# GpSimd reads its table of freed pairs once for two rounds of the ring, 16 registers at a time

**Profile.** How to read it: one execution, slowest core, us unless ns; L and a number is a source line. 1 busy time by engine, 2 the same in 40 slices (tenths; PEclk the granted TensorE clock), 3 DMA queues, 4 the chain that set the end, 5 groups by cost and what they waited for, 6 DMA issues and landing times.

```text
span 3957.4 us, 117111 instructions
## 1 busy us (share of the span) xinstructions
PE 3027.8 (77%) x29094; PEld 2268.8 (57%) x29094; DVE 2876.5 (73%) x10472; ACT 1544.5 (39%) x3818; POOL 2677.0 (68%) x2834
## 2 busy tenths in 40 slices
PE   5888116777776797777765898887898987889887
PEld 3444004555554475555544777776777776777775
DVE  9999215777776677777767777776777776788887
ACT  1000004666666246666652333332333332232322
POOL 5777765777776267777755777775676665677774
PEclk8777557999999899999996999999999999999998
DMA  3222127888888268888884444443444443444443
GB/s 73 56 55 53 31 86 233 236 235 237 237 236 201 80 188 236 235 237 235 237 175 127 121 125 123 121 125 109 119 124 120 122 119 99 113 118 117 115 115 103
DMA packets 386489, 576.46 MB, mean 146 GB/s; under 512 B 134783, under 2 KB 272434, under 8 KB 386164
## 3 DMA queue, kind: packets, MB, share of 16 engines
q0 software_dynamic: 155264, 442.19, 40.3%
q1 hardware_dynamic: 176106, 123.75, 10.7%
q10 hardware_dynamic: 54794, 6.81, 1.1%
HBM read 531.36 MB, written 41.07 MB: 145 GB/s over the span
## 4 chain that ended last, share of the span: by engine, by line
issue 20%; PE 18%; POOL 17%; DMA 13%; DVE 8%; DVEq 4%; ACT 1%; POOLq 1%; ACTq 1%; SPq 0%
POOL gring L685 7%; PE bank L1319 7%; POOL ht L653 6%; DMA ht<-kv_rows,src_i 5%; DMA gring<-h_rows,gidx 5%; POOL gring L653 4%; PE bank L1270 3%; DMA gring<-kv_rows,src_i 3%; PE bank L1302 2%; DVE region L2022 2%; DVE rings L2015 2%; PE bank L1211 1%; PE bank L1232 1%; DVEq L2022 1%; DVEq L2015 1%
## 5 line engine op out<-in xcount | busy, mean ns | idle before, releaser
L685 POOL DMA_INDIRECT gring<-h_rows,gidx x1248 | 1203.3, 964 | 501.0 <-issue 372.9
L1319 PE MATMUL bank<-ht,rings 128*128 128x96 f32 x6192 | 860.7, 284 | 191.7 <-DVE region L2022 182.3
L1319 PEld LDWEIGHTS bank<-ht,rings 128*128 128x128 f32 x6192 | 769.0, 194 | 373.3 <-issue 319.3
L1401 ACT ACTIVATE rings<-rings 128x512 f32<-128x512 f32 x774 | 487.4, 630 | 1213.5 <-DVE rings L2015 1180.4
L2015 DVE TENSOR_TENSOR rings<-bank,gring 128x256 f32<-128x256 f32 x1548 | 652.1, 422 | 383.3 <-POOLq L666 243.6
L653 POOL DMA_INDIRECT gring<-kv_rows,src_i x512 | 488.9, 955 | 242.9 <-issue 139.2
L653 POOL DMA_INDIRECT ht<-kv_rows,src_i x512 | 488.7, 955 | 172.5 <-issue 133.3
L2022 DVE TENSOR_TENSOR region<-region,bank 128x192 f32 x1548 | 545.4, 352 | 34.2 <-PE bank L1319 14.5
L1440 ACT ACTIVATE ht<-ht,ntop 128x129 f32<-128x129 f32 x1024 | 413.1, 404 | 314.2 <-DVE ntop L1957 309.6
L633 POOL DMA_INDIRECT edge_records<-rings x416 | 410.8, 987 | 155.1 <-issue 152.4
L1957 DVE CUSTOM_DVE_ANT_0 ht<-bank,rings,ht 128x128 f32<-128x128 f32 x1024 | 356.8, 348 | 197.7 <-PE bank L1244 100.5
(11 more groups left out here) (319 smaller groups left out, 4232.2 us busy)
## 6 DMA issues: line engine op xcount, KB each, us to landing
rings<-node_in_window_T SPq DMA_DIRECT2D x256, 128.0 KB
rings<-edge_attr_T SPq DMA_DIRECT2D x1548, 16.0 KB
gring<-h_rows,gidx POOLq DMA_INDIRECT x1248
kv_rows<-rows SPq DMA_DIRECT2D x50, 258.0 KB, 2.4
ht<-h_rows SPq DMA_DIRECT2D x75, 128.0 KB
gring<-kv_rows,src_i POOLq DMA_INDIRECT x512
ht<-kv_rows,src_i POOLq DMA_INDIRECT x512
region<-edge_records SPq DMA_DIRECT2D x13, 576.0 KB, 6.8
```

The lines of the kernel that those rows point to most:

```text
L685: g.indirect_dma_start(out=gring_r[:, 2 * u + k, :], out_offset=None, in_=h_d[l], in_offset=bass.IndirectOffsetOnAxis(ap=gidx_r[:, half, 2 ...
L1319: ins = pe.matmul(b[:, (2 * k + c) * SEG:(2 * k + c + 1) * SEG], prod[:, slot % RL, (2 * k + c) * P:(2 * k + c + 1) * P], one, start=True, ...
L1401: act.activation(prod[:, slot % RL, :], prod[:, slot % RL, :], ACT.Relu).then_inc(s_msg, 1)
```

**Old kernel.**

| what | value |
|---|---|
| median of three runs | 3954.89 us |
| span of the profiled execution | 3957.4 us |
| TensorE matmul busy | 3027.8 us, 77% |
| VectorE busy | 2876.5 us, 73% |
| GpSimd busy | 2677.0 us, 68% |
| ScalarE busy | 1544.5 us, 39% |
| relational layers, first and last load of `free_t` | 2164.3 to 3892.4 us |

**Computes.**

```python
def _rgcn_layer(x, src, dst, edge_type, edge_attr, W, root, bias, nn_w, nn_b):
    edge_w = edge_attr @ nn_w.T + nn_b
    msg = relu(x[src] * edge_w)
    out = x @ root + bias
    for r in range(3):
        mask = edge_type == r
        m = where(mask[:, None], msg, 0.0)
        s = segment_sum(m, dst, num_segments=n)
        cnt = segment_sum(mask, dst, num_segments=n)
        out = out + (s / maximum(cnt, 1.0)[:, None]) @ W[r]
    return out

x = layernorm(x + attention_layers(x, ...))
h = x
for l in range(3):
    h = _rgcn_layer(h, src, dst, edge_type, edge_attr, W[l], root[l], bias[l], nn_w, nn_b)
x = layernorm(x + h)
```

**Change tried.** The number of registers goes from 8 to 16. In the even rounds after the first, GpSimd loads 16 entries of the table; in the odd rounds it loads none and uses the upper eight registers. Round 1, which follows the round that needs no table, loads its eight entries alone. Of the 25 loads of 8 registers in a layer this leaves one load of 8 and twelve of 16.

```diff
-            free_regs = [g.alloc_register(f"free{u}") for u in range(U)]
+            free_regs = [g.alloc_register(f"free{u}") for u in range(2 * U)]
...
                     if u == 0:
                         g.wait_ge(s_gi, l * GT + trip + 1)
-                        if not first:
-                            g.reg_load(free_regs, free_t[:, bass.ds(trip * U, U)])
+                        if half == 0 and not first:
+                            g.reg_load(free_regs, free_t[:, bass.ds(trip * U, 2 * U)])
+                        elif isinstance(trip, int) and trip == 1:
+                            g.reg_load(free_regs[U:2 * U], free_t[:, U:2 * U])
                     if not (first and u < LAND):
                         landed(0, (u - LAND) % U, trip if u >= LAND else trip - 1)
...
                     if not first:
-                        freed = g.snap(free_regs[u], min_val=1, max_val=RPAIRS) & FREEMASK
+                        freed = g.snap(free_regs[half * U + u], min_val=1, max_val=RPAIRS) & FREEMASK
                         g.wait_ge(s_prod, freed + l * RPAIRS)
                         g.wait_ge(s_sp, freed + l * RPAIRS)
```

**Outcome.** Run time stayed within half a per cent, up by 0.26%.

The change makes the kernel slightly slower. The median of seven runs is 3965.39 us (3957.84 to 3967.70), that of seven runs of the kernel before beside it 3952.68 us (3950.01 to 3955.63). The ratio is 1.0026, with a 95% interval of 1.0015 to 1.0037: about 10 us, and between 6 and 15.

What follows compares the result with a forecast made beforehand. GpSimd was taken to nearly set the pace in the three relational layers. Loads save about 1 us, shifts between rounds lie little on the path, and 1 us is added for longer pauses: 3956 us, within 3945 to 3966 us.

Steps and rivals of the forecast that it cites:

- a change of 1 us: Whole kernel: 1 us added to the time, because one long pause hurts slightly more than two short ones.
- The load's own time: GpSimd's sequencer: sixteen registers load in about 1.1 us, 40 us for 36; all loads 41.3 us instead of 42.5.
- the way to faster: Rounds without a load: sixteen load in about 0.57 us, signals pass 0.57 us earlier, 20 us less, 3935 us; faster 0.14.
- Odd rounds give nothing back: Odd rounds' start: the load ran under queued gathers, so starting 0.57 us earlier without it gives the gather nothing.
- The half microsecond more "still nearly fits": Even rounds' start: some 0.5 us more of load still nearly fits under the gathers already queued.
- GpSimd nearly sets the pace: Three relational layers: gathers busy 1203.3 us, VectorE idles 243.6 us for GpSimd's signal, so time on GpSimd could count.
- The ring of eight slots: Between GpSimd and VectorE: its eight slots even out signals that come later in one round and earlier in the next.
- A late landing signal evens out between rounds: Where VectorE waits for the signal: even rounds about 0.54 us later, odd ones 0.57 us earlier, evened out.

**Why the prediction was right in its range and wrong in its likeliest case.**

The main cause of the measured outcome: sixteen registers load in 1058 ns instead of 567, and at the start of the even rounds, behind the loop's branch, that outlasts what covered the load of eight: the two gathers which GpSimd still has ahead, and the sequencer's wait until an earlier pair has landed. GpSimd then stands idle for 0.89 us instead of 0.57 ahead of the round's first gather, 36 times. That is 11.5 us, where the kernel lost about 10 (ratio 1.0026, 3965.39 us). The experiment that shows it: with the same long loads moved to the odd rounds, ahead of which there is no branch, the ratio to the kernel before was 0.9994 (0.9986 to 1.0003). With the long load cut into two of eight, the second in the middle of the round, it was 0.9998.

The measured 3965.39 us lie within the stated 3945 to 3966 us, but by 0.6 us, and that is partly luck: a change of 1 us was forecast and about 10 us came. A loss of over 0.2% had a chance of 0.20, the time within 0.2% one of 0.66, and the loss was 0.26%.

- **The load's own time: right.** The prediction carried the 67 ns a register between four and eight registers on to 1.1 us for sixteen. It was 1.06 us. The total of all loads hardly changed, and the way to faster (sixteen registers as quick as eight) wasn't open. That the estimate came so near was luck in part: the four registers had been loaded on SP and the eight on GpSimd. On SP one register takes 280 ns and four take 298, 6 ns for each more; on GpSimd it is 61 ns for each more.
- **Odd rounds give nothing back: right.** The load that was taken from them had run under queued gathers, as predicted, and also under the sequencer's wait for the landing, which the prediction left out: the landing signal goes out 1.57 us after the start of the second to last gather with that load and 1.56 us without it (medians). The idle time ahead of their first gather was 0.49 us before and 0.51 us after.
- **The half microsecond more "still nearly fits": wrong, and this is the step that failed.** It was mis-sized, 1 us in the sum for a term of about 10, and the 1 us was worked out from no row. There were two faults. First, the row it rested on was the start of an odd round, and the long loads stand in even ones. For odd rounds the sentence is true: there long loads cost nothing. In even ones the loop's branch and its arithmetic let the load begin 0.75 us after the second to last gather has started, not 0.43 us. Second, the time from the landing signal to the start of the gather was counted as room, and it is path: 0.28 us go to the instructions between them, and 0.8 us pass from the last of these to the start of the gather. Of the 1.2 us from the signal at 3025.2 us to the gather at 3026.39 us only 0.1 us was free; what else was free there lay ahead of the signal, in the sequencer's wait for the landing. In an even round of the kernel before, at 3001 us, there was next to nothing of either: the load ended 0.18 us before the signal, of which 0.12 us pass in any case, and the gather started 0.8 us after the sequencer's last instruction, with no time left over.
- **GpSimd nearly sets the pace: right, and more than was made of it.** The extra idle time ahead of the even rounds' first gather came out in the end time almost in full. With the sixteen registers loaded by two loads of eight, one right behind the other, it was 36 x 0.38 = 13.7 us against a ratio of 1.0037 (about 14.7 us). With the landing signal sent ahead of the long load it was 36 x 1.07 = 38.5 us against 1.0082 (about 32 us). The ring of eight slots evened out little of it.
- **A late landing signal evens out between rounds: not the point, and not shown by itself.** With the signal sent ahead of the long load it went out about as early as in the kernel before (1.58 us after the start of the second to last gather, against 1.53), and the kernel was 0.8% slower. So what counts most in these runs is when the gather is issued. In the change VectorE's idle time for the signal hardly grew (243.6 to 246.6 us).

**What to carry to other kernels.**

In this kernel a load of registers on a sequencer is free only as long as it fits under what its engine has still queued and under the waits that the sequencer has ahead anyway, here the one for a landing; two short pauses at different places can be free where one of the same total is not. So count the time from the sequencer's last instruction to the start on the engine as part of the path, not as slack, and read the very place where the work is going to stand: the round behind a loop's branch had 0.32 us less room than the one in the middle of the turn. If loads are to be batched, put the long one where there is no branch ahead of it, but look first whether batching saves anything at all, and here no gain shows (0.9994 at the best place, with an interval of 0.9986 to 1.0003).

**What the runs showed of the hardware that had not been expected.**

- A load of registers on GpSimd's sequencer has no large fixed price: 567 ns for eight, 1058 ns for sixteen, so 61 ns for each of the second eight. On SP's sequencer it looks otherwise: 280 ns for one register, 298 ns for four. On GpSimd batching saves 76 ns on two loads and one address computation of 60 ns.
- The branch at the end of a loop turn, with the arithmetic around it, delays what follows by 0.32 us, though the three instructions of it that the trace records take 32, 53 and 50 ns.
- GpSimd's sequencer needs 0.8 us from its last instruction ahead of a gather to the recorded start of that gather when the engine is idle (median of 327 gathers before and 324 after the change); between two queued gathers 0.3 us pass.
- The same program took a median of 3952.68, 3966.54 and 3950.95 us in three jobs, more apart than the effect studied. Only kernels of one job can be compared.
